# 16-bit search keys and digits, eight gathers ahead and overflow weights by register in a four-layer transformer kernel

**Profile.** How to read it: one execution, slowest core, us unless ns; L and a number is a source line. 1 busy time by engine, 2 the same in 40 slices (tenths; PEclk the granted TensorE clock), 3 DMA queues, 4 the chain that set the end, 5 groups by cost and what they waited for, 6 DMA issues and landing times.

```text
span 554.9 us, 7961 instructions
## 1 busy us (share of the span) xinstructions
PE 455.1 (82%) x2913; PEld 299.7 (54%) x2913; DVE 310.0 (56%) x797; ACT 171.6 (31%) x353; POOL 155.1 (28%) x182
## 2 busy tenths in 40 slices
PE   4899976499949888767799899798999778776983
PEld 2477654267625554344598865453333246645962
DVE  4799676513344678688333335964444679843321
ACT  2544264144312321200132256311212244321331
POOL 4200000377633001000377641000000133405752
PEclk9999889689979999897799999998999999995997
DMA  6900200035630000103089850030000500022210
GB/s 197 350 0 2 72 8 1 22 93 163 209 90 1 1 1 1 43 1 94 27 264 286 249 122 4 1 122 1 28 28 30 185 16 2 0 77 67 74 41 2
DMA packets 30247, 41.31 MB, mean 74 GB/s; under 512 B 7235, under 2 KB 24139, under 8 KB 30080
## 3 DMA queue, kind: packets, MB, share of 16 engines
q1 hardware_dynamic: 24624, 33.23, 18.2%
q0 software_dynamic: 5296, 7.17, 6.0%
q10 hardware_dynamic: 288, 0.39, 0.2%
HBM read 33.87 MB, written 7.63 MB: 75 GB/s over the span
## 4 chain that ended last, share of the span: by engine, by line
PE 49%; DVE 29%; DMA 6%; issue 6%; ACT 5%; POOL 4%; POOLq 0%; SPq 0%; DVEq 0%; ACTq 0%
PE bank L1092 3%; PE bank L1042 3%; DVE mx L1886 3%; PE bank L1100 3%; PE bank L1144 3%; DVE lg L1889 3%; PE bank L1140 3%; DVE ind L2297 3%; PE bank L1136 3%; PE bank L1024 2%; PE bank L815 2%; DVE rden L1900 2%; ACT pr L1506 2%; PE bank L714 1%; DVE lg L1879 1%
## 5 line engine op out<-in xcount | busy, mean ns | idle before, releaser
L457 POOL TENSOR_TENSOR rstd<-ve,neghalf 128x4 f32<-128x4 f32 (+1 forms) x15 | 16.2, 1079 | 203.2 <-DVE ve L1779 198.2
L1042 PE MATMUL bank<-zero_bf 128*128 128x512 bf16 x160 | 47.2, 429 | 9.2 <-DMA lg<-choices 6.6
L714 PE MATMUL bank<-A,xaT 128*128 128x512 f32 x64 | 30.6, 601 | 2.4 <-ACT xaT L1407 2.4
L1042 PEld LDWEIGHTS bank<-zero_bf 128*128 128x128 bf16 x160 | 16.5, 112 | 27.2 <-issue 10.4
L508 POOL DMA_INDIRECT xgr<-rows,idx x16 | 15.7, 980 | 49.3 <-DVE idx L2209 44.7
L2342 DVE TENSOR_TENSOR PT<-bank,sg 128x512 f32<-128x512 f32 x16 | 11.1, 692 | 30.7 <-ACT sg L1613 30.7
L2391 DVE TENSOR_TENSOR PT<-bank,sg 128x512 f32<-128x512 f32 x16 | 11.1, 692 | 28.8 <-PE bank L1356 28.8
L484 POOL DMA_INDIRECT A<-rows,from_row x15 | 14.4, 962 | 42.9 <-DVE from_row L2207 38.7
L1506 ACT ACTIVATE pr<-lg 128x1024 f32<-128x1024 f32 x16 | 16.9, 1057 | 28.2 <-DVE lg L1889 28.2
L1613 ACT ACTIVATE sg<-bank 128x512 f32<-128x512 f32 x18 | 10.6, 597 | 46.9 <-PE bank L1140 46.9
L2421 DVE TENSOR_TENSOR PT<-bank,sg 128x384 f32<-128x384 f32 (+1 forms) x15 | 8.1, 543 | 29.9 <-PE bank L1227 15.7
(11 more groups left out here) (405 smaller groups left out, 1116.5 us busy)
## 6 DMA issues: line engine op xcount, KB each, us to landing
wbig<-in_fw SPq DMA_DIRECT2D x16, 768.0 KB, 4.6
wbig<-in_fw SPq DMA_DIRECT2D x8, 544.0 KB, 5.4
wbig<-in_fw SPq DMA_DIRECT2D x8, 512.0 KB, 4.4
wbig<-in_aw SPq DMA_DIRECT2D x1, 2048.0 KB, 9.2
rows<-xn SPq DMA_DIRECT2D x3, 512.0 KB, 3.4
wbig<-in_fw SPq DMA_DIRECT2D x8, 192.0 KB, 2.4
choices<-rowpad SPq DMA_DIRECT2D x1, 1024.0 KB, 13.8
lg<-choices SPq DMA_DIRECT2D x4, 256.0 KB, 3.6
```

What stands on the lines that cost most here:

```text
L714: mm = pe.matmul(bank[2 * j + c][:, :], xaT[:, j, :], A[:, b, 8 * c:8 * c + 8, :].rearrange("p h k -> p (h k)"), start=True, stop=True)
L1042: pe.matmul(bank[free][:, :], zero_bf[:, 0:P], zero_bf[:, :], start=True, stop=True)
```

**Old kernel.**

| | before |
|---|---|
| median of 3 runs | 560.52 us |
| lowest and highest | 558.29 and 561.49 us |
| the profiled execution | 556.63 us |
| its span in the trace | 554.9 us |
| TensorE's mean granted clock in it | 0.936 of full |
| busy: PE / DVE / ACT / POOL | 455.1 / 310.0 / 171.6 / 155.1 us |

**Computes.**

```python
# FFN 0: 8 experts, two per token, 512 hidden; an expert keeps its 320 largest gates
gate = sum(where(topk_experts == e, topk_probs, 0)); vals, idx = top_k(gate, 320)
y = y.at[idx].add(vals[:, None] * (relu(xf[idx] @ W1[e]) @ W2[e]))
# FFN 1: 16 experts; each takes the 128 tokens with its largest scores
topk_weight, topk_idx = top_k(softmax(x @ gate_w.T).T, 128)
eo = (gelu(xg @ Wg[e].T) * (xg @ Wu[e].T)) @ Wd[e].T * topk_weight     # 512 hidden
out = zeros.at[topk_idx].add(eo) + shared_expert(x)
# FFN 2: 16 experts computed for all tokens, weighted by the two largest probabilities, and a shared one
# FFN 3: each token goes to its argmax expert of 8, with 352 hidden
out = (silu(x @ gate_w[e].T) * (x @ up_w[e].T)) @ down_w[e].T
```

**Patch.**

1. *Search.* The 30 bits of a gate's pattern are split into two halves of 15 bits. `key_high` holds the upper half as a 16-bit integer; after five digits `key_rest` is made: 0 where the upper half is below the one found, 65535 where above, else the lower half plus 1. Candidates are 16-bit too, the order inside `ind` is candidate, then expert, and the step is added in f32. The maximum now reads over a strided view.
2. *Lists.* The digits and the numbers that they are compared with are bf16, experts innermost in the one-hots; `slotc` goes (the slots are written as integers at once) and a copy of the two digits comes. Some small constants are new.
3. *FFN 1.* Eight gathers go ahead in place of four; the ring has 9 tiles.
4. *FFN 3.* The weights of an overflow block are loaded by SyncE, with the expert in SyncE's registers, into the place of a block that is finished; blocks 8 to 14 are computed as blocks 0 to 7.
5. *Fillers.* 10 to 6 in the search, 4 to 8 ahead of FFN 0's experts, and two more before each `spread_rows` and 3 to 4 after in FFN 1.

The diff, cut to its core:

```diff
-XGR = 6
+MORE_LOADS = [10, 10, 6, 6]
+XGR = 9
...
+            sp.wait_ge(S("block_experts"), 1)
+            _, more_experts = nc.values_load_multi_w_load_instructions(eoff[0:1, 0:BLOCKS - 8], engines=(mybir.EngineType.SP,),
+                                                                       min_val=0, max_val=7)
+            for o in range(BLOCKS - 8):
+                sp.wait_ge(S("x_down"), 48 + o + 1)
+                if o >= 4:
+                    sp.wait_ge(S("x_gate3"), 8 + (o - 4) + 1)
+                sp.dma_start(w3[:, o * F3_UNIT:(o + 1) * F3_UNIT], fw3[bass.ds(more_experts[o], 1)].rearrange("e p n -> p (e n)")
+                             ).then_inc(S(f"w_in{o % 4}"), 16)
...
-                chain(pool.iota(kstep[:, :, :], pattern=[[0, DIGITS], [1, 8]], base=0, channel_multiplier=0))
+                for i in range(HALF_DIGITS):
+                    chain(pool.iota(kstep[:, i, :], pattern=[[8 ** (HALF_DIGITS - 1 - i), 8]], base=0, channel_multiplier=0,
+                                    allow_small_or_imprecise_dtypes=True))
...
-                for e in range(4):
+                for e in range(8):
                     gather(e)
                 pool.wait_ge(S("x_stored"), 16)
+                pool.wait_ge(S("idx"), 4)
                 for e in range(16):
-                    if e + 4 < 16:
+                    if e + 8 < 16:
                         pool.wait_ge(S("x_T"), 8 + e + 1)
-                        if e + 4 == 8:
-                            pool.wait_ge(S("idx"), 4)
-                        gather(e + 4)
+                        gather(e + 8)
                     scatter_add(e)
...
-                def up_more(b):
-                    at = base[b - 8]
-                    pe.wait_ge(S("x_Tc"), 24 + b + 1)
-                    pe.wait_ge(S("x_sg"), 16 + b - 1)
-                    pe.matmul(bank[2 + b % 2][:, 0:F3_I], x3T[:, b % 2, :], w3[:, bass.ds(at, F3_I)], start=True, stop=True)
-                    pe.wait_ge(S("x_h"), 48 + b - 1)
-                    pe.matmul(bank[4 + b % 2][:, 0:F3_I], x3T[:, b % 2, :], w3[:, bass.ds(at + F3_I, F3_I)],
-                              start=True, stop=True).then_inc(S("x_up"), 1)
...
-                def turn_hidden(b):
+                def down(b):
                     pe.wait_ge(S("x_h"), 48 + b + 1)
-                    if b == 8:
-                        pe.wait_ge(S("eo"), 36 + 7)
-                    else:
-                        pe.wait_ge(S("x_hTc"), HT0 + b - 8)
+                    if b >= 2:
+                        pe.wait_ge(S("eo"), 36 + b - 1)
                     for m, (c, k) in enumerate(F3_CHUNKS):
-                        mm = pe.transpose(bank[6][0:k, m * P:(m + 1) * P], h3[:, b % 2, c:c + k], ident[:, :])
-                    mm.then_inc(S("x_hT"), 1)
...
+                        at = (b % 8) * F3_UNIT + 2 * F3_I + c
+                        mm = pe.matmul(bank[6 + b % 2][:, 0:D], h3[0:k, b % 2, m * P:(m + 1) * P], w3[0:k, at:at + D],
                                        start=(m == 0), stop=(m == 2))
...
-                for i in range(DIGITS):
-                    dve.tensor_scalar(kstep[:, i, :], kstep[:, i, :], 3 * (DIGITS - 1 - i), None,
-                                      ALU.logical_shift_left).then_inc(S("dve_step"), 1)
-                step[0] += 2 + DIGITS
+                step[0] += 3
...
-                chain(dve.tensor_copy(sl_i[:, 0, 0:n], slotc[:, 0:n]))
                 dve.tensor_scalar(lo, si, 15, None, ALU.bitwise_and)
                 chain(dve.tensor_scalar(hi, si, 4, None, ALU.logical_shift_right))
+                chain(dve.tensor_copy(digits_bf[:, :, 0:n], sl_i[:, 1:3, 0:n]))
+                hi, lo = [ev(digits_bf[:, k, :], layer) for k in range(2)]
 
...
-                    return dve.tensor_tensor(group(dst, g), group(digit, g).unsqueeze(3).broadcast_to([P, T, ng, c]),
-                                             num_i[:, 0:c].unsqueeze(1).unsqueeze(1).broadcast_to([P, T, ng, c]), ALU.is_equal)
+                    return dve.tensor_tensor(dst[:, g], group(digit, g).unsqueeze(2).broadcast_to([P, T, c, ng]),
+                                             num_bf[:, 0:c, 0:ng].unsqueeze(1).broadcast_to([P, T, c, ng]), ALU.is_equal)
...
-                gates = ev(rq, layer)
-                chain(dve.memset(best[:, 0, 0:e, 0:1], 0.0))
+                gates_i = rq[:, 0:n].bitcast(I32)
+                chain(dve.tensor_scalar(key_i[:, 0, 0:n], gates_i, HALF_KEY, None, ALU.logical_shift_right))
+                chain(dve.tensor_copy(key_high[:, 0:n], key_i[:, 0, 0:n]))
+                chain(dve.memset(best[:, 0, 0:1, 0:e], 0.0))
+                keys = key_high
                 for i in range(DIGITS):
-                    now, nxt = best[:, i % 2, 0:e, :], best[:, (i + 1) % 2, 0:e, :]
-                    chain(dve.tensor_tensor(cand[:, 0:e, 1:8], now[:, :, 0:1].bitcast(I32).broadcast_to([P, e, 7]),
-                                            kstep[:, i, 1:8].unsqueeze(1).broadcast_to([P, e, 7]), ALU.bitwise_or))
-                    dve.tensor_tensor(ind[:, :, 0:7 * e].rearrange("p t (e k) -> p t e k", k=7),
-                                      gates.unsqueeze(3).broadcast_to([P, T, e, 7]),
-                                      cand[:, 0:e, 1:8].bitcast(F32).unsqueeze(1).broadcast_to([P, T, e, 7]),
+                    now, nxt = best[:, i % 2, :, 0:e], best[:, (i + 1) % 2, :, 0:e]
+                    if i == HALF_DIGITS:
+                        chain(dve.tensor_tensor(ev(past, layer), ev(key_high, layer), now[:, 0:1, :].broadcast_to([P, T, e]), ALU.subtract))
+                        chain(dve.scalar_tensor_tensor(out=past[:, 0:n], in0=past[:, 0:n], scalar=float(1 << HALF_KEY), in1=key_low[:, 0:n],
+                                                       op0=ALU.mult, op1=ALU.add))
+                        chain(dve.memset(best[:, i % 2, 0:1, 0:e], 1.0))
+                        chain(dve.tensor_scalar(key_rest[:, 0:n], past[:, 0:n], 65535.0, 0.0, ALU.min, ALU.max))
+                        keys = key_rest
+                    chain(dve.tensor_tensor(cand[:, :, 0:e], now[:, 0:1, :].broadcast_to([P, 7, e]),
+                                            kstep[:, i % HALF_DIGITS, 1:8].unsqueeze(2).broadcast_to([P, 7, e]), ALU.add))
+                    dve.tensor_tensor(ind[:, :, 0:7 * e].rearrange("p t (k e) -> p t k e", k=7),
+                                      ev(keys, layer).unsqueeze(2).broadcast_to([P, T, 7, e]),
+                                      cand[:, :, 0:e].unsqueeze(1).broadcast_to([P, T, 7, e]),
                                       ALU.is_ge).then_inc(S("compared"), 1)
+                    if i == 0:
+                        chain(dve.tensor_scalar(key_i[:, 1, 0:n], gates_i, (1 << HALF_KEY) - 1, None, ALU.bitwise_and))
+                    if i == 2:
+                        chain(dve.tensor_scalar(key_low[:, 0:n], key_i[:, 1, 0:n], 1.0, None, ALU.add))
                     if layer == 0 and i == 1:
                         dve.tensor_scalar(pair_of[:, :, :, :], pair_id, mod16[0:48, 0:1], None, ALU.is_equal)
                     if layer == 1:
                         shared1_beside(i)
                     dve.wait_ge(S("counted"), DIGITS * layer + i + 1)
-                    chain(dve.scalar_tensor_tensor(out=now[:, :, 1:8], in0=bank[4][:, 0:7 * e].rearrange("p (e k) -> p e k", k=7),
-                                                   scalar=cap, in1=cand[:, 0:e, 1:8].bitcast(F32), op0=ALU.is_ge, op1=ALU.mult))
-                    chain(dve.tensor_reduce(nxt[:, :, 0:1], now, AX.X, ALU.max))
-                thr = best[:, DIGITS % 2, 0:e, 0:1].rearrange("p e k -> p (e k)").unsqueeze(1).broadcast_to([P, T, e])
-                dve.tensor_tensor(ev(above, layer), gates, thr, ALU.is_gt)
-                dve.tensor_tensor(ev(tied, layer), gates, thr, ALU.is_equal).then_inc(S("tied"), 1)
+                    chain(dve.scalar_tensor_tensor(out=now[:, 1:8, :], in0=bank[4][:, 0:7 * e].rearrange("p (k e) -> p k e", k=7),
+                                                   scalar=cap, in1=cand[:, :, 0:e], op0=ALU.is_ge, op1=ALU.mult))
+                    chain(dve.tensor_reduce(nxt[:, 0:1, :].rearrange("p k e -> p e k"), now.rearrange("p k e -> p e k"), AX.X, ALU.max))
```

More of the change, by code:

```diff
@@ L13 @@
 U8 = mybir.dt.uint8
+U16 = mybir.dt.uint16
 P = 128
@@ L34 @@
 DIGITS = 10
+HALF_DIGITS = 5
+HALF_KEY = 15
 W_COLS = [512 + 512, 3 * 512, 3 * 128]
@@ L1198, in experts3 @@
                 mm.then_inc(S("tok_mm"), 1)
-                pe.wait_ge(S("block_experts"), 1)
-                _, base = nc.values_load_multi_w_load_instructions(
-                    eoff[0:1, 0:BLOCKS - 8], engines=(mybir.EngineType.PE,), min_val=0, max_val=7 * F3_UNIT,
-                    skip_runtime_bounds_check_because="each offset is the smaller of a count and 7, times F3_UNIT")
                 pe.wait_ge(S("w3_in"), 16 * 8)
@@ L1617, in experts0 @@
                     act.wait_ge(S("small"), g + 1)
```

(8 more changed lines are left out.)

139 lines of the change are left out of this document (67 added, 72 removed).

**Outcome.** Run time went down by 3.0%.

The changed kernel took 543.60 us (median of four runs, 541.52 to 546.14), the kernel before, measured beside it, 560.75 (four runs): a ratio of 0.970, 95% interval 0.965 to 0.976. Measured again, with six and eleven runs, the two took 543.57 and 557.63, a ratio of 0.974 (0.971 to 0.977).

What follows compares the result with a forecast made beforehand. Bounds: VectorE's chain in the searches, TensorE, GpSimd and DMA all near their ends in the second FFN, an engine-to-engine chain in overflow blocks. 0.75+1.3+2.4+1.3+2.5+6.1 = 14.35 saved; 560.5−14.4 = 546.1 us, range 541 to 553.5.

Steps and rivals of the forecast that it cites:

- Searches: Expert searches of first and second FFN: 16-bit compares shorten the VectorE chain, saving 0.75 and 2.4 us.
- The step from a one-tensor row to two 16-bit elements in the time of one 32-bit pair: Search compares: two 16-bit tensors taken at 0.52 ns an element, so 448 elements take 0.391 us.
- The rival of a slow compare: Searches and lists: 16-bit compare runs one element at a time; saving 5.2 us, time 555.3; chance 0.10.
- Lists: One-hots and tile products in both FFNs' lists at half the stream: 1.3 us saved in each.
- fillers 0: Filler matmuls: counts change by about one net, all run in waits; 0, or −0.5 to +1.6 with clock gaps.
- Eight gathers: Second FFN: eight gathers ahead instead of four bring the last result earlier, saving 2.5 us (bounds 0 and 4.9).
- the 1.5 to spare: End of second FFN: normalized x ready at 335.7, taken by TensorE at 337.07, so that path has 1.5 us spare.
- The rival of scatters that land later: Second FFN: gathers keep DMA full, landings grow beyond 6.1 us; whole change slower past 8.2; chance 0.03.
- The rival of a second FFN that keeps its pace: Second FFN: DMA at 0.87, earlier gathers only delay weights; 2.5 us less saved, time 548.6; chance 0.18.
- the forecast's own signs of being wrong: Compares keeping 1.09 us, second FFN's wait moving to weights, or the granted clock changing between the touched stages.
- Overflow blocks: Last FFN: blocks 8 to 14 spaced 2.11 us like the first eight, saving 6.1 us (bounds 4.5 and 6.5).
- the stores catch up by block 13: Last FFN's overflow blocks: GpSimd's stores catch up by block 13, so GpSimd does not become the bound, 2 us spare.

Runs made afterwards that it cites:

- 32-bit lists: Changed kernel with the lists' digits, numbers and tile numbers held as 32-bit floats, order and layout kept: 544.78 us.
- the kernel with more fillers: Changed kernel with more filler matmuls around the first FFN's lists and ahead of its experts (16 for 8): 541.72 us.
- three accumulators: Changed kernel with three scatter accumulators in turn in place of two, and six result tiles for three, in the second FFN: 541.11 and 542.44 us.

**Why the prediction was right, point by point.**

*Searches* (0.75 and 2.4): 0.7 to 1.0 and 3.0 in the two profiles of the changed kernel. The step from a one-tensor row to two 16-bit elements in the time of one 32-bit pair was right, and the compare with 32-bit types shows it alone. The Trainium skill (VectorE: DVE Perf Modes, "What auto-detection actually checks") states two elements a cycle where every tensor is 16-bit with step 1; the 0.626 and 0.392 agree. The rival of a slow compare is out. The terms hold closer than the columns: in the second search a digit at the full clock takes 2.31 for 2.70, 0.39 saved for 0.40 forecast, and the four operations in the middle cost 1.05 (3.36 for 2.31), as forecast; in the first it is 1.66 for 1.86 and 0.88 for 0.85. What the 3.0 has above the 2.4 is the clock, 0.6 to 0.8, and luck.

*Lists* (1.3 and 1.3): 1.6 and 1.8. The size holds, the ground for the second does not: "all run in waits" was said of the fillers. TensorE's timeline of before, behind the second search, shows how little cover they had:

```profile
259.10 3.58 PE L1042 MATMUL bank<-zero_bf 128*128 128x512 bf16 x10
262.61 0.58 PE L1322 MATMUL bank<-kblk 128*64 128x128 bf16 x7
```

The ten ended at 262.68 and the list matmuls behind them at 263.6, 1.0 before VectorE, done with its one-hots, took them up (264.61); one-hots that are shorter by 1.86 take that cover away, and the cut from 10 to 6 is part of the gain. The step "fillers 0" failed: undone, they cost 1.1 to 1.9 of lists 1. In the first FFN's experts 0.9 to 1.1 was given back in the two profiles of the changed kernel (42.66 and 42.80 for 41.75), for which the forecast had no term. The stretch at 0.50 there is as long in both kernels (101.3 to 114.9 before, 100.2 to 113.8 changed) and ends as long after the search (22.4 and 22.6 after its last count began); but with shorter lists the experts start earlier in it, and 6.9 us of them lie in it for 5.1. So in these executions the change itself gave back over half of the gain of lists 0. Of nine executions equal up to there, seven took 42.5 to 42.9; in two the clock rose early, and they took 41.4 and 41.5.

*Eight gathers* (2.5): mis-sized, and the step that failed is the last one. Up to the last result the chain was priced well: counted from the first gather, that result ends 2.8 and 2.0 earlier in the two profiles of the changed kernel (53.66 and 54.46 for 56.42), the last scatter lands 1.5 and 0.8 earlier (1.3 forecast), and the last down projection ends at 318.4 and 318.2 on the old scale. The forecast passed the 2.5 on to the end whole. But TensorE, which now ends its projections 4.8 earlier, stands for 2.3 and 3.3 us at that result and is then granted 0.50 for 3.4 us; from the last result to the x it needs 14.2 in both, for 13.55 before. So it takes the x only 2.1 and 1.3 earlier. (One wait of 2.4, in the kernel with more fillers, had no such stretch behind it.) Nor has the path through x the 1.5 to spare that the forecast gave it: its normalized x starts only 1.0 and 0.4 earlier, and with 32-bit lists and with more fillers, where the clock stayed up, TensorE waited 1.5 and 1.1 for it.

The rival of scatters that land later put the turn at landings of 8.2; one reached 8.97, but the median stayed at the 4.7 of the earlier trace rows and the stage was no longer than in the other profile, whose longest is 6.7 (66.93 for 67.55). That gathers moved ahead make landings longer is not shown. The rival of a second FFN that keeps its pace came near in the column (0.4 to 1.0 gained) for a reason that was only half its own: the DMA share stayed at 0.87, but three accumulators, which loosen the chain and even add bytes, gained 2.0 in the stage. So the chain of landings, not the bytes alone, is the bound. Two of the forecast's own signs of being wrong showed in part: waits for weights came (1.8 and 1.5), beside the larger ones for the last result, and the granted clock behind the stage changed.

*Overflow blocks* (6.1): 5.2 to 5.6. The intervals were exact (2.11); in the tail GpSimd pauses before the 13th store and the last two queue behind it, 1.3 apart: the last addition ends at 533.39 and its store starts at 534.68. From the start of block 14 to that of its store it is 4.75, for 4.1 forecast. The step "the stores catch up by block 13" did not hold.

Sum of the stage columns: 0.96+1.60−0.91+3.02+1.79+0.99+5.39 = 12.8 of the 13.5 in the spans. The rest is what lies between them: 0.3 gained ahead of the first search, 0.8 lost between the first FFN's experts and the second search, and 1.1 gained behind the start of the x, which TensorE takes sooner. The total came out near 14.35 as errors of both signs met: the fillers, and in the second search the clock, gave more; the first FFN's experts, the gathers and the tail less. That is luck in part. The time missed for another reason: the medians differ by 17.2 in the first pair and by 14.1 in the second, and 546.1 came out 2.5 too high with the saving nearly right. It was taken off 560.52; four later medians of the kernel before are 557.6 to 558.6, and off those the forecast's saving gives 543.3 to 544.3. The forecast's −0.5 to +1.6 for the clock had no row behind it; the runs show 0.6 to 0.8 in search 1 and 0.8 in lists 1 from the clock alone.

**What to carry to other kernels.**

Filler work is work: before shortening what it hides behind, count what it lasts at the low clock, and cut it with the same edit. Where each scatter waits for the landing of an earlier one, work moved ahead comes to stand at that chain (18.5 us of waits where there were none); break it (another accumulator) before adding depth. Where an engine is made to wait that did not wait before, look at the clock that it is granted afterwards. Compare an execution only with those that met the low clock for as long: here that alone made 0.6 to 1.5 in a stage. And a type pays where its operation is on the chain, as the compare and the one-hots were here, which the chain of waits shows before any edit.

**What the runs showed of the hardware that was not expected.**

The 13th of the 15 result stores started 1.61 to 1.62 us after its address was set in every one of the 14 traces, where stores that find the queue free take 0.73; neither the timing of the last FFN nor 16 more instructions moved it. In six of these traces a transfer of 16 KB of instructions starts 0.25 to 0.27 us after that address was set, in two others one runs near it, and in six none is on record there: a lead, and no more. Compares of two 16-bit tensors ran at (0.626−0.392)/448 us = 0.52 ns an element although one is broadcast over the tiles and the other over the candidates; the innermost step is 1 in both. And the longest landing of a scatter was 9.0 us in one execution of the changed kernel and 6.7 in another.
